# Expert up projection with transposed result: weights stationary, streamed by DMA into eight buffers

**Profile.** One profiled execution on the slowest core, in us unless ns is written; L12 is line 12 of the kernel. 1 busy time (PEld: TensorE's weight loads), 2 busy tenths in 40 slices (PEclk: granted clock), 3 DMA queues, 4 the chain that ended last, 5 costly groups with the idle time before them and its releaser, 6 DMA issues.

```text
span 597.5 us, 11003 instructions
## 1 busy us (share of the span) xinstructions
PE 494.4 (83%) x3176; PEld 392.7 (66%) x3176; DVE 380.7 (64%) x1226; ACT 249.9 (42%) x580; POOL 310.9 (52%) x388
## 2 busy tenths in 40 slices
PE   2887999999996799996469898988999379999960
PEld 1555998998984465563347776777778247777740
DVE  4824698888773433332379999999998524444426
ACT  3353565555552554553132333424333135555530
POOL 4345478888743146666224465655666415445540
PEclk9765899889895899999579999999999769999995
DMA  8999900000008322220200000040000021121106
GB/s 229 373 340 356 364 16 19 19 15 18 17 21 278 102 56 70 66 74 23 63 9 10 22 24 28 28 159 14 15 20 14 31 53 52 52 62 53 41 11 211
DMA packets 43023, 51.20 MB, mean 86 GB/s; under 512 B 7809, under 2 KB 28604, under 8 KB 42839
## 3 DMA queue, kind: packets, MB, share of 16 engines
q1 hardware_dynamic: 37087, 41.65, 21.8%
q0 software_dynamic: 4544, 8.44, 4.3%
q10 hardware_dynamic: 1336, 0.43, 0.4%
HBM read 23.05 MB, written 28.35 MB: 86 GB/s over the span
## 4 chain that ended last, share of the span: by engine, by line
PE 43%; DVE 26%; DMA 11%; POOL 8%; issue 7%; ACT 4%; POOLq 0%; SPq 0%; DVEq 0%; ACTq 0%
DMA ys<-ysb,back 7%; PE ps L1543 6%; PE ps L1533 6%; PE ps L1405 5%; DVE x L1041 4%; DVE den L1013 3%; PE ps L1329 3%; DMA rows<-pay,slot 3%; PE ps L1450 3%; DVE mx L1047 3%; PE ps L1552 3%; PE ps L1296 2%; POOL qr L491 2%; POOL ys L537 2%; POOL rows L484 2%
## 5 line engine op out<-in xcount | busy, mean ns | idle before, releaser
L537 POOL DMA_INDIRECT ys<-ysb,back x78 | 76.3, 978 | 86.3 <-DVE ysb L1219 50.5
L1208 DVE TENSOR_TENSOR big<-ps,region_b 128x512 f32<-128x512 f32 x39 | 27.0, 691 | 46.0 <-PE ps L1533 45.4
L511 POOL DMA_INDIRECT rows<-pay,slot x32 | 32.7, 1021 | 45.2 <-DVE slot L1063 40.3
L1543 PEld LDWEIGHTS ps<-w2b,big 128*128 128x128 f32 x312 | 37.8, 191 | 24.7 <-issue 24.7
L491 POOL TENSOR_TENSOR qr<-qsm,mhalf 128x16 f32<-128x16 f32 x16 | 47.4, 2963 | 2.9 <-DVE qsm L857 2.8
L484 POOL DMA_INDIRECT rows<-pay,slot x32 | 33.8, 1056 | 28.0 <-DVE slot L998 21.6
L733 ACT COPY big<-ps 128x256 f32<-128x256 f32 (+1 forms) x78 | 36.8, 471 | 19.7 <-PE ps L1552 19.7
L1543 PE MATMUL ps<-w2b,big 128*128 x312 | 42.3, 279 | 2.2 <-ACT big L733 2.2
L725 ACT ACTIVATE big<-big 128x512 f32<-128x512 f32 x39 | 24.6, 632 | 41.9 <-DVE big L1208 41.9
L1533 PE MATMUL ps<-region_a,xsT 128*128 x78 | 41.8, 619 | 0.0
L1533 PE MATMUL ps<-region_b,xsT 128*128 x78 | 40.0, 595 | 0.0
(11 more groups left out here) (267 smaller groups left out, 1302.4 us busy)
## 6 DMA issues: line engine op xcount, KB each, us to landing
rows<-empty SPq DMA_DIRECT2D x68, 258.0 KB, 4.4
xs<-rows SPq DMA_DIRECT2D x78, 64.5 KB, 1.8
region_b<-in_L_ffn_W_dram SPq DMA_DIRECT2D x2, 1024.0 KB, 9.3
region_a<-in_L_ffn_W_dram SPq DMA_DIRECT2D x1, 2048.0 KB, 15.1
yb_all<-ys SPq DMA_DIRECT2D x16, 128.0 KB, 2.0
region_b<-in_L_ffn_b_dram SPq DMA_DIRECT2D x1, 2048.0 KB, 7.3
keys<-ys SPq DMA_DIRECT2D x8, 256.0 KB, 4.1
ys<-ysb,back POOLq DMA_INDIRECT x78, 2.3
```

Of the source, the lines that this page charges most:

```text
L537: pool.indirect_dma_start(ys[l][:, :], bass.IndirectOffsetOnAxis(back[j % XB][:, 0:1], 0), ysb[j % 2], None, bounds_check=2 * T - 1, oob_i ...
L1543: ins = mm((MC, MD)[s][:, 0:D], hT[s][:, k * P:(k + 1) * P], w2[:, expert[t], k, :], start=k == 0, stop=k == nk - 1)
```

**Timings so far.**

| what | value |
|---|---|
| median of 3 runs | 600.42 us (596.53 to 605.63) |
| profiled execution, its own time | 599.26 us |
| its span in the trace | 597.5 us |
| TensorE busy (matmul) | 494.4 us, 83% |
| VectorE, ScalarE, GpSimd busy | 380.7, 249.9, 310.9 us |
| chain that ended last, by engine | PE 43%, DVE 26%, DMA 11%, POOL 8%, issue 7%, ACT 4% |
| mean granted TensorE clock | 0.905 of full speed |

**Reference program.**

```python
# layer 0 (hidden width 256)
probs = softmax(xf @ Wr); topk_p, topk_i = top_k(probs, 2)      # then normalised to gates
h = silu(einsum('td,edh->teh', xf, W1)) * einsum('td,edh->teh', xf, W3)
out = einsum('ted,te->td', einsum('teh,ehd->ted', h, W2), gate)
# layer 1 (hidden width 512)
h = gelu(einsum('td,edp->etp', xf, W1) + b1[:, None, :])        # tanh form
out = einsum('te,etd->td', router_weights, einsum('etp,epd->etd', h, W2) + b2[:, None, :])
```

**Patch.** The up projection swaps its operands: the weights are stationary and the transposed rows move, in four blocks of 128 hidden columns, so that the result arrives transposed and the transposes of line 1552 are gone. The up weights no longer lie in SBUF for all experts: per tile, SyncE reads a second row number from `sched` and loads that expert's block (256 KB) into one of eight `upw` buffers, in the first stage as two loads (W1 and W3), in the second as one. In the second stage the bias is now a value per partition and goes into four activations on ScalarE; the copy of xsT moves there from ScalarE to VectorE. The y buffers become four, and GpSimd takes the destinations straight from xs, without the copy `back`.

```diff
+    WB = 8
+    YB = 4
-        w1b = region_a[:, 0:E * F1].rearrange("p (e f) -> p e f", e=E)
-        w13 = region_b[:, :].rearrange("p (e f) -> p e f", e=E)
-        b1bc = region_b[:, :].rearrange("p (e f) -> p e f", e=E)
+        upw = [sb(f"upw{i}", [P, F1]) for i in range(WB)]
+        b1rows = sb("b1rows", [E * F1 // P, P])
+        b1T = sb("b1T", [P, E, F1 // P])
-        ysb = two("ysb", [P, D])
+        ysb = [sb(f"ysb{i}", [P, D]) for i in range(YB)]
+        up_rows = [W.rearrange("e c f -> (e c) f") for W in (W1_0, W3_0, W1_1)]
...
 # SyncE, start of the kernel and of the stages
-                    sp.dma_start(w13[:, :, 0:F0], W1_0.rearrange("e c f -> c e f")).then_inc(ld["moe0"], 16)
-                    sp.dma_start(w13[:, :, F0:2 * F0], W3_0.rearrange("e c f -> c e f")).then_inc(ld["moe0"], 16)
-                    sp.dma_start(w1b, W1_1.rearrange("e c f -> c e f")).then_inc(ld["moe1"], 16)
+                    sp.dma_start(b1rows[:, :], b1_1.rearrange("e (k p) -> (e k) p", p=P)).then_inc(ld["moe1"], 16)
-                    sp.dma_start(b1bc, b1_1.rearrange("(a e) f -> a e f", a=1).to_broadcast([P, E, F1])).then_inc(ld["moe1"], 16)
 # SyncE, each tile
                     if j >= XB:
                         sp.wait_ge(m["Tx"], m.count("Tx", j - XB + 1))
-                    if j >= XB:
-                        sp.wait_ge(m["back"], m.count("back", j - XB + 1))
+                        sp.wait_ge(sentb[k], sentb_count(l, j - XB))
                     r = sp.value_load(sched[l][0:1, 1, at(j)], min_val=0, max_val=SLOTS - P)
                     sp.dma_start(xs[k][:, :], rows[l][bass.ds(r, P), :]).then_inc(xs_in[k], 16)
+                    w = j % WB
+                    if j >= WB:
+                        sp.wait_ge(m["up"], m.count("up", j - WB + 1))
+                    c0 = sp.value_load(sched[l][0:1, 2, at(j)], min_val=0, max_val=(E - 1) * P)
+                    if l == 0:
+                        sp.dma_start(upw[w][:, 0:F0], up_rows[0][bass.ds(c0, P), :]).then_inc(upw_in[w], 16)
+                        sp.dma_start(upw[w][:, F0:2 * F0], up_rows[1][bass.ds(c0, P), :]).then_inc(upw_in[w], 16)
+                    else:
+                        sp.dma_start(upw[w][:, :], up_rows[2][bass.ds(c0, P), :]).then_inc(upw_in[w], 16)
 # GpSimd: the copy "back" is gone, one loop
+                for j in range(NJ):
+                    pool.wait_ge(xs_in[j % XB], xs_count(l, j))
                     pool.wait_ge(m["y"], m.count("y", j + 1))
+                    pool.indirect_dma_start(ys[l][:, :], bass.IndirectOffsetOnAxis(xs[j % XB][:, D:ROW].bitcast(I32), 0),
+                                            ysb[j % YB][:, :], None, bounds_check=2 * T - 1,
                                             oob_is_err=False).then_inc(sentb[j % XB], 16)
 # ScalarE, second stage
+                            for k in range(F1 // P):
+                                ins = act.activation(hT[s][:, k * P:(k + 1) * P], S[s][:, k * P:(k + 1) * P], ACT.Gelu_apprx_tanh,
+                                                     bias=b1T[:, expert[t], k:k + 1])
+                            ins.then_inc(m["hT"], 1)
 # VectorE, first stage (second: copies xsT)
+                        dve.tensor_tensor(hT[s][:, 0:F0], ha[s][:, 0:F0], S[s][:, F0:2 * F0], ALU.mult).then_inc(m["hT"], 1)
-                        if t >= 2:
-                            dve.wait_ge(sentb[(t - 2) % XB], sentb_count(l, t - 2))
+                        if t >= YB:
+                            dve.wait_ge(sentb[(t - YB) % XB], sentb_count(l, t - YB))
 # TensorE
+                        pe.wait_ge(upw_in[t % WB], upw_count(l, t))
-                        mm(S[s][:, :], xsT[s], up[:, expert[t], :], start=True, stop=True).then_inc(m["up"], 1)
+                        for k in range(F1 // P):
+                            ins = mm(S[s][:, k * P:(k + 1) * P], upw[t % WB][:, k * P:(k + 1) * P], xsT[s], start=True, stop=True)
+                        ins.then_inc(m["up"], 1)
-                        for k in range(nk):
-                            ins = tr(TP[s][:, k * P:(k + 1) * P], ha[s][:, k * P:(k + 1) * P], ident[:, :])
-                        ins.then_inc(m["Th"], 1)
```

More of the change, by code:

```diff
@@ L106, in bass_xattn_moe_two_layers @@
         vals0 = region_a[:, :].rearrange("p (b c h v) -> p b c h v", b=NBATCH, c=CH, h=H)
-        w1b = region_a[:, 0:E * F1].rearrange("p (e f) -> p e f", e=E)
-        b2bc = region_a[:, E * F1:E * F1 + E * D].rearrange("p (e d) -> p e d", e=E)
-        region_b = sb("region_b", [P, E * 2 * F0])
-        w13 = region_b[:, :].rearrange("p (e f) -> p e f", e=E)
-        b1bc = region_b[:, :].rearrange("p (e f) -> p e f", e=E)
+        b2bc = region_a[:, 0:E * D].rearrange("p (e d) -> p e d", e=E)
+        upw = [sb(f"upw{i}", [P, F1]) for i in range(WB)]
+        b1rows = sb("b1rows", [E * F1 // P, P])
+        b1T = sb("b1T", [P, E, F1 // P])
         w2a = sb("w2a", [P, E, F0 // P, D])
@@ L218, in bass_xattn_moe_two_layers @@
         rf2 = sb("rf2", [1, NJ])
-        sched = [sb("sched0", [1, 2, NJ], I32), sb("sched1", [1, 2, NJ], I32)]
+        sched = [sb("sched0", [1, 3, NJ], I32), sb("sched1", [1, 3, NJ], I32)]
         xs = [sb(f"xs{i}", [P, ROW]) for i in range(XB)]
-        back = [sb(f"back{i}", [P, 1], I32) for i in range(XB)]
         xsT = two("xsT", [P, P])
@@ L263, in bass_xattn_moe_two_layers @@
         ONLY1 = ["c1", "comb", "ffg", "th", "gg", "ffh", "fo", "den", "norm", "scr"]
-        MOE = ["back", "Tx", "xsT", "up", "act1", "act2", "Th", "hT", "down", "y"]
+        MOE = ["Tx", "xsT", "up", "act1", "hT", "down", "y"]
         ONCE = {"margin": 1, "cnt": 1, "plan": 9, "sched": 1, "g1": 1, "gates": 3, "zero": 1}
@@ L271, in bass_xattn_moe_two_layers @@
                 "wqT": 2, "wqTs": 2, "fk": H, "keys1": H}
-        PRO1 = ["fv", "foldT", "fT", "vals1", "vals1o"]
+        PRO1 = ["fv", "foldT", "fT", "vals1", "vals1o", "b1T", "b1Ts"]
         att0 = Stage("a", BOTH + ONLY0)
@@ L286, in bass_xattn_moe_two_layers @@
         xs_in = [sem(f"xs_in{i}") for i in range(XB)]
+        upw_in = [sem(f"upw_in{i}") for i in range(WB)]
         sent = [sem(f"sent{i}") for i in range(2)]
@@ L307, in xs_count, with upw_count @@
             return 16 * (l * ring_uses(j % XB) + j // XB + 1)
+        def upw_count(l, j):
+            per = (32, 16)
+            return per[l] * (j // WB + 1) + (per[0] * -(-(NJ - j % WB) // WB) if l else 0)
         LAG = (8, 8)
@@ L354, in _ @@
                     sp.dma_start(w2b[:, :, :, :], W2_1.rearrange("e (k p) d -> p e k d", p=P)).then_inc(ld["moe1"], 16)
-                    sp.dma_start(w1b, W1_1.rearrange("e c f -> c e f")).then_inc(ld["moe1"], 16)
+                    sp.dma_start(b1rows[:, :], b1_1.rearrange("e (k p) -> (e k) p", p=P)).then_inc(ld["moe1"], 16)
                     sp.dma_start(b2bc, b2_1.rearrange("(a e) d -> a e d", a=1).to_broadcast([P, E, D])).then_inc(ld["moe1"], 16)
-                else:
-                    sp.wait_ge(M[0]["up"], M[0].count("up", NJ))
-                    sp.dma_start(b1bc, b1_1.rearrange("(a e) f -> a e f", a=1).to_broadcast([P, E, F1])).then_inc(ld["moe1"], 16)
                 sp.wait_ge(m["sched"], m.count("sched", 1))
@@ L532, in moe @@
                 m = M[l]
-                def send(j):
+                for j in range(NJ):
+                    pool.wait_ge(xs_in[j % XB], xs_count(l, j))
                     pool.wait_ge(m["y"], m.count("y", j + 1))
-                    pool.wait_ge(m["back"], m.count("back", j + 1))
-                    pool.indirect_dma_start(ys[l][:, :], bass.IndirectOffsetOnAxis(back[j % XB][:, 0:1], 0),
-                                            ysb[j % 2], None, bounds_check=2 * T - 1,
+                    pool.indirect_dma_start(ys[l][:, :], bass.IndirectOffsetOnAxis(xs[j % XB][:, D:ROW].bitcast(I32), 0),
+                                            ysb[j % YB][:, :], None, bounds_check=2 * T - 1,
                                             oob_is_err=False).then_inc(sentb[j % XB], 16)
[L540 to L547, removed]
             for l in range(2):
@@ L707, in moe @@
                 m = M[l]
-                for j in range(NJ + 3):
-                    if j < NJ:
+                if l == 1:
+                    act.wait_ge(pro1["b1T"], pro1.count("b1T", 1))
+                    act.copy(b1T[:, :, :], TP[0][:, 0:E * F1 // P].rearrange("p (e k) -> p e k", e=E)).then_inc(pro1["b1Ts"], 1)
+                    act.wait_ge(pro1["b1Ts"], pro1.count("b1Ts", 1))
+                    act.wait_ge(m["sched"], m.count("sched", 1))
+                    expert = [act.value_load(sched[1][0:1, 0, at(0)], min_val=0, max_val=E - 1)]
+                for j in range(NJ + 1):
+                    if j < NJ and l == 0:
                         act.wait_ge(m["Tx"], m.count("Tx", j + 1))
@@ L717, in moe @@
                         s = t % 2
+                        act.wait_ge(m["up"], m.count("up", t + 1))
                         if l == 0:
```

(51 more changed lines are left out.)

**Forecast.** The prediction took SyncE's queue of row-number readings and loads to set both expert stages' pace: +26 us in the first and -7 in the second, together +19, less a few for fewer starting loads, giving 618 us, range 603 to 632.

**After the run.** New time over old: 1.0586, so slower.

The kernel takes 634.35 us (median of 10 runs, 625.70 to 638.64) where the one before took 601.87 us in the same runs: a ratio of 1.0586, 95% interval 1.0492 to 1.0680. It is slower, and by more than was forecast: 634 lies just above the range of 603 to 632.

The account below looks back on a forecast made before the run.

Parts of the forecast that it names:

- the limit moves to SyncE: Both expert stages: SyncE's queue needs 2.65 and 2.25 us per tile, above TensorE's estimated 1.5 and 1.95.
- the sum for the stages: Both expert stages: load issue plus last tile changes the first by +26 us, the second by -7, together +19.
- the pace of the tiles: SyncE's queue in both expert stages: 39 x 2.65 us in the first, 39 x 2.25 in the second.
- the tail behind the last issue: End of each expert stage: about 8 us for the last tile to land, pass through and be stored.
- fewer loads at the start: Fills at the kernel's start: 2 MB fewer loads take a few us off the +19.
- The other side: Expert stages: fixed load cost overlaps the next load, TensorE binds, about 571 us; faster by over 2% given 0.07.

**Why the direction was right and the size too small.**

**The cause.** The change is slower because SyncE can't issue the loads of a tile as fast as the other engines use them up. Streaming the weights makes SyncE read a second row number per tile and issue one or two more loads, one after the other. In the trace after the change a tile costs 2.67 us of its queue in the first stage and 2.20 in the second, with every buffer free, and each later tile about 0.1 us more. Measured from the first load of rows to the first load of what follows, the first stage grew from 85.1 to 119.8 us; the second stayed (102.6, then 102.5), where TensorE had taken 2.32 us per tile before and the queue now takes 2.28. In the first stage TensorE waited 35.7 us for rows to arrive. Making the weight row a constant, so that its reading falls away and the loads keep their number and size (some tiles then take another expert's weights), took the kernel from 634.35 to 602.6 us; reading the row number twice took it to 670.9; loading an eighth of the bytes from the ninth tile on left it at 632.5. So the serial work in the queue decides, not the bytes. The price of a reading is shown by itself; that of the extra loads is read from the distances of their issues. The Trainium skill, page "DMA: Bandwidth & Descriptors", section "Latency and other measured facts", gives about 600 ns as the floor of a tensor_load. Here a whole extra reading cost 0.5 us of the queue, and the TENSOR_LOAD in a reading is recorded at 0.27 us, both less than that; the measurement decides. The same page of the Trainium skill, section "Issuing engines are not separate DMA queues", says that the time to initiate a DMA "is usually small relative to the DMA itself". For a single load this trace agrees: an issue is recorded at 0.34 to 0.38 us, and rows land 2.0 us after theirs. But readings and issues follow one another in the queue, and together, 2.67 us per tile, they set the pace with the DMA engines only 42% busy.

**What the change gave and what it took.** With the up weights kept in SBUF and all else of the change in place the kernel took 575.1 us; its stages lasted 81.0 and 87.0 us where the kernel before had 85.1 and 102.6. That is the gain of the change, 19.7 us in both stages together. Streaming then takes 38.8 us in the first stage and 15.5 in the second. Net 34.6 us; the two spans differ by 632.7 - 597.5 = 35.2 us, and the medians by 32.5.

**Right: the limit moves to SyncE.** The prediction read from eight loads issued without a wait, 1.10 to 1.15 us apart, against 0.5 us for loads at fixed addresses, that a reading costs 0.6 us and a load 0.5 us, and that eight buffers can't hide a rate. The tile costs in the first eight tiles, 2.67 and 2.20 us, agree with its 2.65 and 2.25 (its own rounded costs add up to 2.7 and 2.2; over 39 tiles that is 2 us more in one stage and 2 less in the other). SyncE waited only 0.4 us in the whole run for a free weight buffer, so the eight of them were not what was short.

**Wrong: the size, 618 us where 634 was measured.** The step that failed is the sum for the stages: two of its terms, the pace of the tiles and the tail behind the last issue, were too small.

*The pace of the later tiles.* It took 39 x 2.65 = 103.4 us for the loads of the first stage; they took 109.6 us (199.56 to 309.15). From the ninth tile on a tile has three more semaphore waits, and with them it takes 2.74 instead of 2.67 us although the buffers are free. And 9 of the 38 intervals are 0.3 to 1.0 us longer than that, some 4 us together. In five of these the issue of a weight load is itself recorded longer, 0.63 to 1.36 us instead of 0.34 to 0.38; in the other four SyncE stands for 0.34 to 0.37 us between two steps of computing an address and issuing, where no wait is recorded. With an eighth of the bytes there are nine as well, so it is not the amount of data; what it is stays open. The longest one:

```profile
276.92 1.36 SPq L379 DMA_DIRECT2D upw<-in_L_ffn_W_dram  x1
```

In the second stage 87.8 us were allowed and 90.4 needed.

*The tail.* It allowed 8 us from the last issue of a stage to its end. That was meant as a single tile's way from landing to its place in `ys`. It took 10.2 us in the first stage and 12.1 in the second. In the second, at the last issue (605.11), TensorE was still to do the row transposes of the last two tiles, at 605.35 and 607.25, with products of earlier tiles in between. In the first, the last result lay in its y buffer at 315.02, but GpSimd started its scatter only at 317.13, right behind the scatters of the tiles before, which it starts 1.27 us apart:

```profile
314.73 0.29 DVE L1225 COPY ysb<-ps 128x128 f32<-128x128 f32 x1 [0.79 <-PE ps L1553]
...
317.13 0.97 POOL L547 DMA_INDIRECT ys<-ysb,xs  x1 [0.30 <-issue]
```

Together 8.4 us in the first stage and 6.7 in the second, which is why the second stage stood still (-0.1 us) where -7 had been forecast. Another 1.3 us were lost between the stages and 0.7 gained ahead of them.

**Wrong: fewer loads at the start would give back a few microseconds.** The first xs load of the first stage was issued at 199.56 us, 0.7 us earlier than before the change, no more than executions differ: with an eighth of the bytes, where nothing ahead of that load is changed, it was issued at 192.28.

**The other side, and what was not seen.** The forecast held that, if TensorE set the pace, about 571 us would result. With resident weights it was 575.1. That the figures agree is in part luck: some 15 us less had been estimated for each stage, and the second did fall by 15.6, but the first by only 4.1, while 7.0 us of the shorter span lie ahead of the first stage, whose start varies by up to 9 us between executions. In the first stage the 81.0 us are no better than the 78.3 that the kernel before reaches with four y buffers alone (592.8 us in all). The scatter now reads its destinations from the xs buffer itself, so the buffer is held until the scatter lands, and with resident weights SyncE waited 25.8 us in that stage for one of the eight to come free; that more of them would shorten it was not run. With the weight row constant it was: twelve in place of eight brought the kernel from 602.6 to 591.8 us, nearly all of it in the second stage (94.7, then 85.0 us). There the eight are the next limit. In the changed kernel itself this wait is 1.2 us and plays no part.

**What to carry to other kernels.**

Before streaming operands at addresses that are found at run time, count the serial steps of the issuing queue per tile (readings, loads, waits) and compare them with the time of the engine that is to be fed; read the cost of a step from a burst of issues in which no buffer is missing, by the distance of their starts and not by the length of one issue. More buffers hide a latency and never a rate. Where a buffer is read by one more consumer, such as a scatter that takes its destinations from it, its ring is held until that consumer is done, and this limit shows only when the one above it is gone.

**What the runs showed that was not expected.**

- A reading of one value into SyncE, with its bounds, costs 0.5 us of its queue, more than the issue of a 128 KB load behind another (0.44 us), while the issue itself is recorded with only 0.34 to 0.38 us. The TENSOR_LOAD in it is 0.27 us.
- Semaphore waits that are met already still cost: with three more of them a tile took 2.74 us of the queue instead of 2.67, and with the weight row constant 2.11 instead of 2.05.
- The stretch ahead of the first stage, the same program in the changed kernel and in the one with an eighth of the bytes, took 199.6 and 192.3 us in two executions, 1.2% of the whole. Effects of a few microseconds were therefore read stage by stage here.
